# Adjacency columns loaded by halves into the place of the attention's low parts, in a four-layer graph kernel

## What was changed

`adj_col` becomes a whole matrix that lies in the same memory as `mt_lo`. A half of a column tile, 256 KB, is loaded by SyncE's queue into the place of a low part as soon as the attention's aggregation step has used that part. TensorE turns half a tile at a time, in alternating banks: six first halves between the second steps of the previous graph's last layer, five halves within the attention's second half, five within layer 2. Layer 2 then goes by halves instead of by tiles. The diagonals, VectorE's remainders, statistics and score masks are put in new places; the sums of squares of the second half go to another bank, and `s_agg` is raised for each of the two banks of an aggregation. The diff is cut to this core.

```diff
-    adj_col = sb("adj_col", [P, CR, NT, P])
-    mt_hi, mt_lo = sb("mt_hi", [P, NT, NODES], F32R), sb("mt_lo", [P, NT, NODES], F32R)
+    mt_hi = sb("mt_hi", [P, NT, NODES], F32R)
+
+
+    with ExitStack() as place:
+        adj_col = sb("adj_col", [P, NT, NODES], F32, place)
+    mt_lo = sb("mt_lo", [P, NT, NODES], F32R)
...
-    sum_bank, row_bank = banks[6], banks[2]
+    sum_banks, row_bank = (banks[6], banks[3]), banks[2]
...
+    COL_AT = {0: (6, 0), 1: (7, 0), 4: (0, 1), 5: (1, 1), 6: (2, 1)}
...
+            def load_col(b, k, h):
+
+                if k < NT - 1:
+                    sp.wait_ge(s_att_used, used_count(b, k, h))
+                else:
+                    sp.wait_ge(s_agg, DT * agg_count(b, 1, h))
+                dst = adj_col[:, k, half_cols(h)].rearrange("p (t m) -> p t m", t=4)
+                src = adj[b, half_cols(h), k * P:(k + 1) * P].rearrange("(t p) m -> p t m", p=P)
+                sp.dma_start(dst, src).then_inc(s_col_in[k][h], 16)
...
+                for k in range(NT - 1):
+                    load_col(b, k, 0)
                 if not first:
                     for t in tiles(0):
                         store(b - 1, t, 1 - buf)
-                if not last:
-                    for t in tiles(0):
-                        if first:
-                            load_x(b + 1, t, 1 - buf)
-                        else:
-                            next_x(b + 1, t, 1 - buf)
+                load_col(b, NT - 1, 0)
+                if not last:
+                    load_xs(b + 1, tiles(0), 1 - buf, first)
                     sp.wait_ge(s_turned[1], turn_att_use(b, NT - 1) + 1)
                     for t in range(4):
                         load_row(b + 1, t)
+                for k in range(4):
+                    load_col(b, k, 1)
                 if not first:
                     for t in tiles(1):
                         store(b - 1, t, 1 - buf)
-                if not last:
-                    for t in tiles(1):
-                        if first:
-                            load_x(b + 1, t, 1 - buf)
-                        else:
-                            next_x(b + 1, t, 1 - buf)
+                for k in range(4, 6):
+                    load_col(b, k, 1)
+                if not last:
+                    load_xs(b + 1, tiles(1), 1 - buf, first)
+                for k in range(6, NT):
+                    load_col(b, k, 1)
                 if not last:
                     for k in range(4, NT):
...
-            def turn_col(b, k):
-                pe.wait_ge(s_diag, b * NT + k + 1)
-                for i in range(2):
-                    turn_free(i, turn_col_use(b, k))
-                    for j in HALF_TILES:
-                        mm = nc.tensor.transpose(turn_bank[i][:, j * P:(j + 1) * P],
-                                                 adj_col[:, k % CR, 4 * i + j, :], ident[:])
-                    mm.then_inc(s_turned[i], 1)
+            def turn_col(b, k, h):
+                if k // 4 == h:
+                    pe.wait_ge(s_diag, b * NT + k + 1)
+                else:
+                    pe.wait_ge(s_col_in[k][h], (b + 1) * 16)
+                i = col_bank(k, h)
+                turn_free(i, turn_col_use(b, k, h))
+                src = adj_col[:, k, half_cols(h)]
+                for j in HALF_TILES:
+                    cols = slice(j * P, (j + 1) * P)
+                    mm = nc.tensor.transpose(turn_bank[i][:, cols], src[:, cols], ident[:])
+                mm.then_inc(s_turned[i], 1)
+
+            def col_turned(b, k, h):
+                pe.wait_ge(s_turn_free[col_bank(k, h)], turn_col_use(b, k, h) + 1)
...
                         mm = nc.tensor.matmul(own, lo, cI2_hi[:], start=False, stop=done)
-                if k == NT - 1:
-                    mm.then_inc(s_agg, 1)
+                    if done:
+                        mm.then_inc(s_agg, 1)
+                if k < NT - 1 and layer == 1:
+                    mm.then_inc(s_att_used, 1)
...
-                out_free(b, 3, h, 0)
+                if h == 0:
+                    out_free(b, 3, 0, 0)
                 for j in HALF_TILES:
-                    mm = nc.tensor.matmul(sum_bank[:, j:j + 1], sq_sum[:, j * P:(j + 1) * P], ones[:, 0:1],
+                    mm = nc.tensor.matmul(sum_banks[h][:, j:j + 1], sq_sum[:, j * P:(j + 1) * P], ones[:, 0:1],
...
                 if not first:
                     for m in range(HT3):
                         second_step(b - 1, 3, 1, m)
-
+                        if m >= 2:
+                            turn_col(b, m - 2, 0)
+                else:
+                    for k in range(6):
+                        turn_col(b, k, 0)
                 for k in range(NT):
                     agg_step(1, k, 1)
-                    if k % 2 == 1:
-                        turn_col(b, k // 2)
-                    if k == 3:
+                    if k in COL_AT:
+                        turn_col(b, *COL_AT[k])
+                    if k == 2:
                         attention_out(b, 0, first)
-                for k in range(NT - 2):
-                    turned(turn_col_use(b, k))
+
+                def step_2(k, h):
+                    col_turned(b, k, h)
                     x_ready(b, 2, k)
-                    for h in range(2):
-                        agg_step(2, k, h)
-                        if k == 0 and h == 0:
-                            attention_out(b, 1, first)
-                    if k + 4 < NT:
-                        turn_col(b, k + 4)
-                    elif k == 5 and not last:
+                    agg_step(2, k, h)
+
+                for k in range(4):
+                    step_2(k, 0)
+                    if k == 1:
+                        attention_out(b, 1, first)
+                    if k > 0:
+                        turn_col(b, k + 2, 1)
+                for k in range(4):
+                    step_2(k, 1)
+                    if k < 2:
+                        turn_col(b, k + 6, 1)
+                for k in range(4, NT):
+                    step_2(k, 0)
+                for k in range(4, NT):
+                    step_2(k, 1)
+                    if k == 4 and not last:
                         aj_rows(b + 1, False)
-                for h in range(2):
-                    for k in range(NT - 2, NT):
-                        turned(turn_col_use(b, k))
-                        x_ready(b, 2, k)
-                        agg_step(2, k, h)
                 for h in range(2):
                     a_ready(b, 2, h)
...
-                agg_step(3, 6, 1)
+                for k in range(6, NT):
+                    agg_step(3, k, 1, None, range(1))
                 rms_sum(b, 0)
-                agg_step(3, 7, 1)
+                for k in range(6, NT):
+                    agg_step(3, k, 1, None, range(1, 2))
...
-                act.wait_ge(s_agg, agg_count(b, layer, h))
...
                 for d in range(DT):
+                    act.wait_ge(s_agg, DT * agg_count(b, layer, h) - 1 + d)
...
                 agg_hi(b, 1, 0)
-                for t in tiles(1):
-                    cover_bias(b, t)
-                turn_col_hi(b, 0, last)
-                turn_col_hi(b, 1, last)
-                turn_col_hi(b, 2, last)
+                for k in range(4):
+                    turn_col_hi(b, k, 0)
+                    cover_bias(b, 4 + k)
+                for k in range(4, NT):
+                    turn_col_hi(b, k, 0)
+                turn_col_hi(b, 0, 1)
+                turn_col_hi(b, 1, 1)
                 for t in tiles(0):
                     x_high(b, 1, t, buf)
+                turn_col_hi(b, 2, 1)
                 agg_hi(b, 1, 1)
-                turn_col_hi(b, 3, last)
-                turn_col_hi(b, 4, last)
+                for k in range(3, 6):
+                    turn_col_hi(b, k, 1)
                 for t in tiles(1):
                     x_high(b, 1, t, buf)
-                for k in range(5, NT):
-                    turn_col_hi(b, k, last)
+                    if t in (5, 6):
+                        turn_col_hi(b, t + 1, 1)
                 agg_hi(b, 2, 0)
...
-                diagonal(b, 0)
-                diagonal(b, 1)
+                for k in range(4):
+                    diagonal(b, k)
                 for t in range(NT):
                     add_covered_bias(b, t, buf)
                 if not last:
@@ -1047,18 +1102,15 @@
                 if not first:
                     rstd_of(b - 1, 3, 1)
                 rstd_of(b, 1, 0)
-                diagonal(b, 2)
                 for t in tiles(0):
                     x_low(b, 1, t, buf)
-                diagonal(b, 3)
-                diagonal(b, 4)
+                for k in range(4, NT):
+                    diagonal(b, k)
+                if not last:
+                    rstd_of(b + 1, 0, 1)
                 rstd_of(b, 1, 1)
                 for t in tiles(1):
                     x_low(b, 1, t, buf)
-                    if t + 1 < NT:
```

(202 more changed lines are left out.)

5 lines of the change are left out of this document (removed).

## What the kernel has to compute

```python
def reference(x, adj, ...):
    x = _layernorm(x + _L0_gnn_ref(...))       # prologue
    # layer 1: attention over adj > 0, with a sink
    z = x @ W.T + bW
    e = leaky_relu(ai + aj^T, 0.2)
    att = softmax(concat[where(adj > 0, e, -9e15), -1e9])[:, :, :n]
    x = _layernorm(x + att @ z)
    # layer 2
    h = relu(((1.0 + eps) * x + adj @ x) @ W1 + b1)        # 512 wide
    x = _layernorm(x + h @ W2 + b2)
    # layer 3
    h = (eps * x + adj @ x) @ W1 + b1                      # 1024 wide
    h = silu(rmsnorm(h, rms_weight))
    return _layernorm(x + h @ W2 + b2)
```

## The kernel as it stood

| | before |
|---|---|
| median of 3 runs | 3112.48 us |
| the profiled execution | 3113.45 us |
| its span | 3111.7 us |
| mean granted TensorE clock | 0.976 |
| TensorE matmul busy | 2895.0 us, 93% |
| VectorE busy | 2082.6 us, 67% |
| ScalarE busy | 1323.5 us, 43% |
| GpSimd busy | 923.3 us, 30% |
| DMA, mean | 58 GB/s |

### Profiler output for the unedited kernel

The page is one execution under the profiler, slowest core; times in us unless marked ns, Lnnn a source line. Parts: engine busy times, 40 slices in busy tenths (PEclk is TensorE's granted clock), DMA queues, the critical chain, the costliest instruction groups (busy, mean ns, idle before and its releaser), DMA issues.

```text
span 3111.7 us, 40093 instructions
## 1 busy us (share of the span) xinstructions
PE 2895.0 (93%) x14794; PEld 2438.7 (78%) x14794; DVE 2082.6 (67%) x4580; ACT 1323.5 (43%) x2468; POOL 923.3 (30%) x1088
## 2 busy tenths in 40 slices
PE   4729999999999999999999999999999999999997
PEld 4618888888888888888888888888888888888886
DVE  3277667685867758586776858676676858677533
ACT  0222634436253543535254453526344362635423
POOL 1113333242233224223322323233332422332230
PEclk8959999999999999999999999999999999999998
DMA  4023040211304030130403012040302103040100
GB/s 131 15 79 115 1 129 7 80 57 36 100 1 136 1 109 28 41 95 1 136 1 116 21 49 88 3 133 1 126 10 76 60 28 109 1 136 1 41 15 14
DMA packets 203442, 180.95 MB, mean 58 GB/s; under 512 B 15568, under 2 KB 184944, under 8 KB 203248
## 3 DMA queue, kind: packets, MB, share of 16 engines
q1 hardware_dynamic: 62560, 109.94, 10.3%
q10 hardware_dynamic: 140688, 68.46, 7.8%
HBM read 161.17 MB, written 17.19 MB: 57 GB/s over the span
## 4 chain that ended last, share of the span: by engine, by line
PE 77%; DVE 10%; ACT 3%; POOL 3%; issue 2%; DMA 0%; SPq 0%; ACTq 0%; POOLq 0%; DVEq 0%
PE bank L729 21%; PE bank L713 17%; PE bank L670 9%; PE bank L672 9%; PE bank L671 9%; PE bank L629 3%; PE bank L638 3%; DVE mt_lo L1095 3%; DVE stat L1137 2%; PE bank L698 2%; POOL x_lo L1014 2%; PE bank L753 1%; PE bank L741 1%; PE bank L649 1%; ACT mt_hi L847 1%
## 5 line engine op out<-in xcount | busy, mean ns | idle before, releaser
L729 PE MATMUL bank<-W,hid 128*128 128x256 f32 x3072 | 695.3, 380 | 5.9 <-ACT hid L922 5.9
L729 PEld LDWEIGHTS bank<-W,hid 128*128 128x128 f32 x3072 | 583.3, 190 | 97.5 <-issue 12.7
L670 PE MATMUL bank<-mt_hi,x_hi 128*128 128x512 f32 x1536 | 642.1, 418 | 0.0
L672 PE MATMUL bank<-mt_hi,x_lo 128*128 128x512 f32 x1536 | 606.0, 395 | 0.0
L671 PE MATMUL bank<-mt_lo,x_hi 128*128 128x512 f32 x1536 | 603.4, 393 | 0.0
L847 ACT ACTIVATE mt_hi<-bank 128x512 fp32r<-128x512 f32 x512 | 279.7, 600 | 583.2 <-PE bank L638 547.7
L1009 POOL TENSOR_TENSOR rstd<-ve,neg_half 128x4 f32<-128x4 f32 x128 | 130.2, 1017 | 908.3 <-DVE ve L1145 908.2
L1215 DVE TENSOR_TENSOR sq_sum<-sq_sum,scratch 128x512 f32<-128x512 f32 x224 | 155.1, 692 | 360.6 <-ACT scratch L917 360.6
L1095 DVE TENSOR_TENSOR mt_lo<-bank,mt_hi 128x512 fp32r<-128x512 f32 x512 | 329.8, 684 | 88.0 <-ACT mt_hi L847 86.2
L672 PEld LDWEIGHTS bank<-mt_hi,x_lo 128*128 128x128 f32 x1536 | 290.8, 189 | 65.5
L713 PE MATMUL bank<-a_hi,W_hi 128*128 128x512 f32 x768 | 332.1, 432 | 0.0
(11 more groups left out here) (139 smaller groups left out, 4609.6 us busy)
## 6 DMA issues: line engine op xcount, KB each, us to landing
adj_col<-in_adj ACTq DMA_DIRECT2D x128, 512.0 KB, 3.9
att<-in_adj SPq DMA_DIRECT2D x128, 512.0 KB, 7.5
out<-x_even SPq DMA_DIRECT2D x64, 128.0 KB, 2.5
out<-x_odd SPq DMA_DIRECT2D x64, 128.0 KB, 1.9
x_even<-in_x SPq DMA_DIRECT2D x56, 128.0 KB, 4.9
x_odd<-in_x SPq DMA_DIRECT2D x56, 128.0 KB, 4.2
G<-in_L_gnn_W SPq DMA_DIRECT2D x2, 2560.0 KB, 14.8
W_f<-in_L_gnn_W SPq DMA_DIRECT2D x1, 1024.0 KB, 9.8
```

What stands on the lines that cost most here:

```text
L670: nc.tensor.matmul(dst[:], hi, mt_hi[:, k, cols], start=k == 0, stop=False)
L672: mm = nc.tensor.matmul(dst[:], lo, mt_hi[:, k, cols], start=False, stop=done and not extra)
L729: mm = nc.tensor.matmul(out_bank[t // 2][:, t % 2 * D:(t % 2 + 1) * D], src[:, t * P:(t + 1) * P], W2[:, m, :], start=(m == 0 and t % 2 == ...
```

## Expected

The prediction took TensorE, busy in 93% of the span, to bound the kernel, with its idle time to be won. Its terms: 3112.5 - 54 - 7 - 7 - 17 + 20 = about 3047 us, between 3020 and 3082 us.

## Timing with the edit

Run time went down by 2.2%.

The changed kernel takes 3044.37 us (median of 4 runs, 3040.92 to 3045.64) against 3112.13 us before: 67.8 us less, a ratio of 0.978 with a 95% interval of 0.9764 to 0.9797. The forecast was 3047 us.

The account below looks back on a forecast made before the run.

Parts of the forecast that it names:

- The columns are loaded a whole phase earlier, so the 55.6 us should nearly go: TensorE's 45 waits for GpSimd's diagonals on freshly loaded column tiles, 55.6 us from 200 to 3000 us; 54 us counted as gain.
- The clock follows the stall: 1.7 us in each of some twelve graphs, of which 17 us should come back: Around and behind a 1.88 us stall, TensorE's clock was 0.66 of full speed; about 20 us lost, 17 to return.
- The other bank removes the 7.1 us: TensorE's wait for the residual that frees the bank of the sums, 7.1 us, goes; 7 us counted as gain.
- The signal by bank should take some 7 of the 9.5 us: TensorE's 9.5 us wait for the remainder freeing the row bank shrinks by some 7 us, by raising the aggregation's signal by bank.
- Some 20 us for new short waits from VectorE's denser stretch: Next graph's statistics between VectorE's remainders hold up work behind them; a guessed loss of 1.3 us a graph, including clock.

## Afterwards

### Why the prediction was right in its total and wrong in several of its steps

**The main cause.** Most of the measured gain of 67.8 us comes from GpSimd's program order. In the kernel before, the diagonals of three column tiles stood behind reciprocal roots and low parts that waited for other engines. With nothing altered but that order, the kernel before took 3053.3 us instead of 3112.0, a gain of 58.6 us, and TensorE's waits for the diagonals fell from 55.6 to 4.6 us. The change uses a better order too, and needs one because it turns the columns earlier; whether the early columns would have cured the waits with the diagonals left behind the roots, no kernel here tells. The Trainium skill ("Trainium Architecture — The Big Picture", section "Inside one NeuronCore") says that each engine has an instruction stream of its own and meets the others only through semaphores. The trace agrees: a diagonal ran right behind a root that had itself waited 9.32 us on VectorE.

**The columns are loaded a whole phase earlier, so the 55.6 us should nearly go.** The wait went, the reason given was wrong. The step that failed took the wait for a diagonal on a freshly loaded tile to be a wait for the load. Two kernels, both with GpSimd's diagonals ahead of the roots, the other bank, the signals by bank and the old order of scores, took 3033.05 us without the early columns and half turns (3029.61 to 3036.57) and 3030.98 us with them (3028.57 to 3033.75). The same step without the other bank and the signals went from 3053.32 to 3051.47 us. The differences of 2.1 and 1.9 us lie within the spread; whether they are anything stays open. The trace shows gifts and costs of the columns that nearly cancel. From 350 to 2900 us TensorE's waits sum to 19.5 us without them and 12.9 with them, and the wait before the first graph is 36.9 us without and 32.7 with them; but 8.3 us of a single wait for VectorE appear in the first graph, where the half turns stand in a row with nothing between them.

**The clock follows the stall: 1.7 us in each of some twelve graphs, of which 17 us should come back.** Right in kind, too large: some 10 us came back. The clock did drop behind some stalls of 1.88 us. This is a slow stretch in the kernel before, on TensorE's timeline:

```profile
1516.99 0.63 PE L670 MATMUL bank<-mt_hi,x_hi 128*128 128x512 f32 x1
1517.42 0.63 PE L671 MATMUL bank<-mt_lo,x_hi 128*128 128x512 f32 x1
...
1519.13 0.40 PE L670 MATMUL bank<-mt_hi,x_hi 128*128 128x512 f32 x1
1519.37 0.40 PE L671 MATMUL bank<-mt_lo,x_hi 128*128 128x512 f32 x1
```

Starts are 0.43 us apart in it and 0.24 us behind it, the engine's levels of 1.2 and 2.4 GHz. The Trainium skill ("TensorE: Matmul & The Clock Gate", section "Part 1: The HAM clock gate (the "warmup" mystery)") names these two levels and the idle engine as the one at the lower; the trace agrees for this stretch, though the same 1.88 us stall left the clock alone in other graphs. But the next diagonal wasn't ready any sooner. Where the clock held, the second wait was 1.59 us, and here it was 0.22:

```profile
1514.52 1.39 PE L638 MATMUL bank<-ident,adj_col 128*128 128x128 f32 x8 [1.88 <-POOL adj_col L1031]
1520.21 1.09 PE L638 MATMUL bank<-ident,adj_col 128*128 128x128 f32 x8 [0.22 <-POOL adj_col L1031]
...
1693.68 1.09 PE L638 MATMUL bank<-ident,adj_col 128*128 128x128 f32 x8 [1.88 <-POOL adj_col L1031]
```

The slow stretch ate a wait. These windows of the kernel before run from one graph's first wait to the next one's (length in us, busy us of TensorE's matmuls, its weight loads and the other engines, then the granted clock, the DMA share and GB/s):

```profile
619.12:798.02 178.90, 173.54 (x897) 146.29 (x897) 127.51 (x281) 81.56 (x151) 56.85 (x66) 1.00 0.18 58
1514.52:1693.68 179.16, 175.17 (x896) 147.55 (x896) 127.76 (x281) 81.55 (x151) 56.85 (x66) 0.99 0.19 59
2409.32:2588.95 179.63, 175.16 (x896) 147.69 (x897) 127.80 (x281) 81.66 (x151) 56.65 (x66) 0.99 0.19 60
2588.95:2767.85 178.90, 175.13 (x897) 147.42 (x897) 127.57 (x281) 81.44 (x151) 56.92 (x66) 0.99 0.18 59
```

A graph with a slow stretch is 1.6 us busier, close to the forecast's 1.7 us, but only 0.00 to 0.73 us longer; the rest had gone into a shorter second wait. Behind the first graph, six graphs have such a stretch, not twelve. Since the forecast set the clock beside the waits as they are seen, 55.6 us, which the slow stretches had already shortened, its term should have been 6 x 1.6 = 9.6 us, an estimate, and not 17. That much did come back: from 300 to 2950 us neither the changed kernel nor the kernel before with GpSimd's order alone altered has a window of 2.5 us with a granted clock below 1.00.

**The busy time.** TensorE's busy time fell by 20.9 us in the change, and the forecast had no term for what isn't the clock's. A matmul of 0.40 us is followed by the next after 0.24 us; where a stall follows, the other 0.16 us counts as busy too. TensorE waits some 50 times less often behind the prologue (106 waits before, 55 after), which makes some 8 us, an estimate; the six slow stretches make 9.6 us. The remaining 3 us I can't divide.

**The other bank removes the 7.1 us.** The second half's sums of squares no longer wait for the residual that frees their bank. Right in kind, too small: with the old bank put back the changed kernel took 3056.6 us instead of 3044.4, 12.2 us more. TensorE's idle time was 7.8 us of it in the traced executions, as the waits say, and its busy time another 3.2 us; the term priced the waits alone.

**The signal by bank should take some 7 of the 9.5 us.** ScalarE copies the first bank of an aggregation while TensorE fills the second. Also right in kind, too small: undone, with the last steps of layer 3 by tile again, it costs 11.2 us (3055.6 us). The wait before the row of factors that comes back is 11.9 us in all, 1.6 us of it a single wait, where the term had counted on 7.

**Some 20 us for new short waits from VectorE's denser stretch.** The sum of the new waits was near, their place was not. TensorE waits 17.3 us for the columns' remainders in the change, 7.0 us of it spread over the graphs and 10.3 us in the first. With GpSimd's order alone put into the kernel before, that wait is 10.4 us already, so that it isn't all due to the early columns. The other loss came from a part that the prediction didn't weigh at all, the new order of score rows, masks and exponentials: with the old order put back, the time falls to 3031.0 us, by 13.4 us.

**The terms together.** GpSimd's order gives 58.6 us, with the clock and the new waits in it; the bank gives 12.2, the signals 11.2, and the score order takes 13.4: 68.6 us, against 67.8 measured. The first was measured in the kernel before and the others in the changed one, so that the agreement leaves little for the columns. The forecast of 3047 us was met because its misses cancel, which is luck. It had 54 + 17 = 71 us for waits and clock where 58.6 us came, 14 us for bank and signals where 23.4 us came, and 20 us of losses where 13.4 us came.

### What to carry to other kernels

When an engine waits for a small instruction of a helper engine, look at what that helper did just before: if the instruction ran the moment another one ended and its data had landed before, the helper's order is the first thing to try, and moving a few lines may give what a new buffering scheme is credited with. An early load is tested by leaving it out with all else kept, not by the kernel that has it. A slower clock between two waits for the same outside event shortens the second wait. As long as the waits stay, its price is what the whole period shows from start to start; if the waits go too, the full length of the slow stretch comes back beside the waits as they are seen.

### What the runs showed of the hardware that I had not expected

The same stall of 1.88 us was followed by a stretch at the lower clock in some graphs and not in others: the period was 178.90 us in most graphs without one, and from 178.90 to 179.63 us across the six slow stretches behind the first graph. Nor does the mean clock rank kernels here: it was 0.979 in the kernel at 3033.05 us and 0.981 in the change at 3044.37 us.
